# A transformer layer on one core: TensorE's steps regrouped by number kind, four buffers for the split FFN activations, and straight code in place of a loop

## The chip, the core and the metric

The kernel runs on one core of one Trainium2 chip. The metric is the device time of an execution in microseconds. Before the change the median of three runs is 1155.62 us (1153.6 to 1157.07).

## What is computed

x is 4 x 1024 tokens of width 512, in float32. Two sublayers follow each other, each with its residual and a layernorm:

```python
# attention: 16 query heads of 32, one key and value head, rope on the first 16 dims
q, k, v = x @ Wq, x @ Wk, x @ Wv
scores = einsum('bhqd,bkd->bhqk', rope(q), rope(k)) * hd ** -0.5 + mask   # 0 <= i - j < 128
x = layernorm(x + softmax(scores) @ v @ Wo + bo)
# FFN, weights rounded to float8_e4m3fn, inner width 1536
gate = silu((x @ q8(gate_w)) * gate_scale)
up = (x @ q8(up_w)) * up_scale
x = layernorm(x + ((gate * up) @ q8(down_w)) * down_scale)
```

## The kernel before

The 4096 tokens are cut into 16 groups of 256, each of two tiles of 128. All weights stay on chip. A float32 factor is mostly split into a high and a low part, so that a product becomes two or three products of lower cost. The work on a group is cut into named steps, and a step exists on each engine that has a part in it: for instance `S.a.r` is, on TensorE, the scores of tile a and four heads r (line 582), on ScalarE a copy of half of them (726), and on VectorE the merge with the other half (847) and the row maximum (850).

TensorE's steps, by the line of their products: XT transposes x (526); KV (538, 540) and Q.a (510 to 512) are the projections; KT and QT.a.r transpose keys and queries (558, 570); S.a.r are scores; PT.a.r transposes probabilities (595); PV.a multiplies them by the values (614); WO.a is the output projection (510 to 512); X1T.a transposes the first layernorm's result (633); G.i and U.i are gate and up for 128 of the 1536 inner columns (647, 648), 8 products each; DN.i is the down projection of the same columns (661), 4 products. XT, KT, QT, PT and X1T are transposes of float32 data; G, U and PV take 16-bit factors; the others are fp32r.

What lies between them on the other engines: E.a.r is the exponential (732), R.a.r the reciprocal (855), N.a.r GpSimd's normalisation (1030), which PT.a.r waits for; PM.a.r masks the transposed probabilities (VectorE, 867). QH.a splits the queries: ScalarE (706), then GpSimd (1024). A1.i (ScalarE 759, VectorE 909) and A2.i (VectorE 915) make the FFN's activation out of G.i and U.i, B.i (ScalarE 765, GpSimd 1039) splits it into `hid_hi` and `hid_lo` for DN.i. G.(i+2) waits for A2.i, since the sums of G and U have two buffers. LN and LNS are the first layernorm, YA, YS (VectorE 934 and 937, GpSimd 966 and 968) and YN (VectorE 943) the second. XB (GpSimd 996) adds the bias to x for the residual.

Nothing on the chip orders the steps but semaphores and each engine's own order, and that is written out by hand, in tables. `FIRST[engine]` is the order of the ramp, with the weights' steps among it: W, WE, WA (rounding of 36 chunks of FFN weights), C (their loads, on SyncE), SW. `ORDER[engine]` is the order of one period: `G.5:2` is G.5 of the group of age 2. Three groups are under way at a time, of age 0, 1 and 2. `run` (line 397 on) makes the program from them: the ramp, then the order for n = 3 by itself, then a loop of six rounds of two periods each, and two periods behind it without what isn't there:

```python
        def run(eng, name, step):
            order = order_of(name)
            ...
            with eng.Fori(0, PAIRS) as j:
                for n in (BEFORE, BEFORE + 1):
                    for age, s in order:
                        step(s, (j, n - age))
```

Inside the loop a wait's threshold is computed from the loop's register (`wait`, line 296). `HID` (3) is the number of buffers of `hid_hi` and `hid_lo`: ScalarE's B.i waits until DN.(i - HID) is through.

Of the kernel before, what the change touches and what calls it, by code (L numbers as in the profile page):

```python
# [61 lines left out]
HID = 3  # L62
# [27 lines left out]
        QT.1.3:1 G.6:0 S.1.0:1 U.6:0 DN.3:0 S.1.1:1 PV.0:1 S.1.2:1 G.7:0 U.7:0 DN.4:0 G.8:0 S.1.3:1 WO.0:1 U.8:0  # L90
        DN.5:0 XT:2 G.9:0 PT.1.0:1 U.9:0 DN.6:0 KV:2 PT.1.1:1 G.10:0 DN.7:0 PT.1.2:1 U.10:0 G.11:0 PT.1.3:1 Q.0:2 KT:2
        PV.1:1 DN.8:0 U.11:0 WO.1:1 QT.0.0:2 QT.0.1:2 DN.9:0 QT.0.2:2 QT.0.3:2 DN.10:0 S.0.0:2 DN.11:0 X1T.0:1 S.0.1:2
        X1T.1:1 S.0.2:2 G.0:1 S.0.3:2 U.0:1 PT.0.0:2 G.1:1 Q.1:2 PT.0.1:2 U.1:1 G.2:1 U.2:1 DN.0:1 G.3:1 U.3:1
        QT.1.0:2 QT.1.1:2 QT.1.2:2 QT.1.3:2 PT.0.2:2 G.4:1 U.4:1 PT.0.3:2 S.1.0:2 DN.1:1
    """,
    "scalar": """
        XT:0 W.0:0 W.1:0 KV:0 KH:0 SW.2:0 W.2:0 W.3:0 KT:0 QH.0:0 W.4:0 W.5:0 QT.0.0:0 QT.0.1:0 QT.0.2:0 QT.0.3:0
        W.6:0 S.0.0:0 W.7:0 S.0.1:0 E.0.0:0 S.0.2:0 W.8:0 SW.3:0 S.0.3:0 W.9:0 E.0.1:0 PT.0.0:0 E.0.2:0 W.10:0
        PT.0.1:0 W.11:0 E.0.3:0 QH.1:0 PT.0.2:0 W.12:0 W.13:0 PT.0.3:0 QT.1.0:0 QT.1.1:0 QT.1.2:0 QT.1.3:0 S.1.0:0
        W.14:0 O2.0:0 S.1.1:0 W.15:0 E.1.0:0 S.1.2:0 E.1.1:0 S.1.3:0 E.1.2:0 W.16:0 PT.1.0:0 XT:1 W.17:0 E.1.3:0  # L100
        PT.1.1:0 W.18:0 KH:1 W.19:0 PT.1.2:0 W.20:0 PT.1.3:0 QH.0:1 W.21:0 KT:1 W.22:0 O2.1:0 QT.0.0:1 QT.0.1:1 W.23:0
        W.24:0 QT.0.2:1 QT.0.3:1 X1T.0:0 S.0.0:1 W.25:0 X1T.1:0 S.0.1:1 E.0.0:1 W.26:0 A1.0:0 W.27:0 A1.1:0 B.0:0
# [28 lines left out]
        W.0:0 W.1:0 W.2:0 XB:0 QH.0:0 W.3:0 W.4:0 W.5:0 W.6:0 KV:0 W.7:0 N.0.0:0 W.8:0 N.0.1:0 W.9:0 N.0.2:0 W.10:0
# [969 lines left out]
```

## Time and profile before

| | |
|---|---|
| median of three runs | 1155.62 us |
| the profiled execution | 1145.59 us |
| its span, first to last instruction | 1143.8 us |
| mean granted clock of TensorE | 0.969 |
| busy: TensorE, VectorE, ScalarE, GpSimd | 92%, 76%, 63%, 51% |
| products and transposes on TensorE | 7969 |
| DMA, mean over the span | 28 GB/s |

An engine's share is its busy time over the span. For TensorE the granted clock counts too: 1.00 is its higher level, 2.4 GHz, 0.5 the lower, 1.2 GHz. Durations of products overlap, so the pace of a run of products is the distance between their starts. "issue" as the end of an idle time says that no other engine and no transfer released the engine.

### The profile page before, as it was taken

How to read it: one execution, taken by the hardware profiler on the slowest of the kernel's cores; microseconds unless marked ns; L12 is line 12 of the kernel's file. 1: busy time of each engine (PE TensorE's matmuls, PEld its weight loads, DVE VectorE, ACT ScalarE, POOL GpSimd, SP SyncE). 2: the span in 40 equal slices, each digit the busy share in tenths (PEclk: the TensorE clock that was granted, in tenths of full speed). 3: DMA queues.
4: the chain of work that ended last, by engine and by line, in shares of the span. 5: the costliest groups of instructions: out<-in, count | busy, mean ns of one | idle time of the engine just before them, and what ended most of it. 6: DMA issues, size and time to landing. Idle time of an engine off the chain costs nothing.

```text
span 1143.8 us, 23733 instructions
## 1 busy us (share of the span) xinstructions
PE 1052.3 (92%) x7969; PEld 852.7 (75%) x7969; DVE 874.6 (76%) x1665; ACT 718.4 (63%) x2029; POOL 583.0 (51%) x738
## 2 busy tenths in 40 slices
PE   3456898999999989998999999999999999999996
PEld 3344676787888778887778778888778878887875
DVE  5788898869787777868778776978778776877864
ACT  3776785656666755756566565666667566666622
...
DMA packets 30529, 31.78 MB, mean 28 GB/s; under 512 B 6680, under 2 KB 19376, under 8 KB 30384
## 3 DMA queue, kind: packets, MB, share of 16 engines
...
q14 instruction: 71, 0.58, 0.2%
...
## 4 chain that ended last, share of the span: by engine, by line
PE 38%; issue 30%; POOL 18%; DVE 9%; DMA 2%; ACT 2%; POOLq 1%; SPq 0%; DVEq 0%; ACTq 0%
POOL prob L1030 6%; PE gu L647 6%; PE gu L648 6%; PE down L661 5%; POOL hid_lo L1039 5%; PE turned L614 4%; PE pair L582 3%; POOL q_part L1024 2%; DMA out<-x 2%; POOL rstd L966 2%; PE pair L570 2%; POOL rstd L968 2%; PE turned L510 2%; PE turned L512 2%; PE turned L511 2%
## 5 line engine op out<-in xcount | busy, mean ns | idle before, releaser
L1039 POOL TENSOR_TENSOR hid_lo<-mlp_tmp,hid_hi 128x256 fp32r<-128x256 f32 x192 | 142.7, 746 | 249.9 <-ACT hid_hi L765 249.5
L1030 POOL TENSOR_TENSOR prob<-prob,recip 128x512 f32<-128x512 f32 x128 | 142.6, 1119 | 156.4 <-DVE recip L855 156.1
L732 ACT ACTIVATE prob<-prob,top 128x128 f32<-128x128 f32 x512 | 198.0, 390 | 21.8 <-DVE top L850 21.8
L647 PE MATMUL gu<-x1t_hi,gate_q 128*128 128x256 f16 x768 | 179.7, 274 | 19.1 <-issue 13.2
L647 PE MATMUL gu<-x1t_hi,up_q 128*128 128x256 f16 x768 | 180.4, 275 | 0.0
L648 PE MATMUL gu<-x1t_lo,up_q 128*128 128x256 f16 x768 | 180.2, 275 | 0.0
L648 PE MATMUL gu<-x1t_lo,gate_q 128*128 128x256 f16 x768 | 178.8, 273 | 0.0
L661 PE MATMUL down<-down_q,hid_hi 128*128 128x512 f32 x384 | 164.2, 428 | 1.0 <-POOL hid_lo L1039 1.0
L661 PE MATMUL down<-down_q,hid_lo 128*128 128x512 f32 x384 | 152.7, 398 | 0.0
L847 DVE COPY_PREDICATED prob<-seen_q,pair 128x512 f32<-128x512 uint8 x128 | 94.1, 735 | 68.8 <-ACT prob L726 67.2
L759 ACT ACTIVATE mlp_tmp<-gu,half_g 128x256 f32<-128x256 f32 x192 | 89.8, 468 | 86.6 <-PE gu L648 73.3
L726 ACT ACTIVATE prob<-pair,pos 128x512 f32<-128x512 f32 x128 | 87.6, 685 | 57.0 <-PE pair L582 55.1
L1024 POOL TENSOR_TENSOR q_part<-q_part 128x1024 f32<-128x1024 f32 x32 | 76.1, 2377 | 85.9 <-ACT q_part L706 85.9
L867 DVE TENSOR_TENSOR ptc<-pt,seen_h 128x1024 f16<-128x1024 f16 x128 | 106.6, 835 | 16.9 <-issue 15.1
L739 ACT ACTIVATE pt<-turned 128x512 f16<-128x512 f32 x128 | 75.6, 590 | 63.8 <-PE turned L595 63.6
L765 ACT ACTIVATE hid_hi<-mlp_tmp 128x256 fp32r<-128x256 f32 x192 | 79.0, 413 | 58.2 <-DVE mlp_tmp L915 50.7
L647 PEld LDWEIGHTS gu<-x1t_hi,gate_q 128*128 128x128 bf16 x768 | 75.1, 98 | 41.7 <-issue 22.1
L582 PE MATMUL pair<-k_stack,q_stack 128*128 128x256 f32 x512 | 91.5, 302 | 11.9 <-DVE prob L847 10.4
L582 PEld LDWEIGHTS pair<-k_stack,q_stack 128*128 128x128 f32 x512 | 73.6, 194 | 34.0 <-DVE prob L847 22.6
L909 DVE SCALAR_TENSOR_TENSOR mlp_tmp<-mlp_tmp,gu 128x256 f32<-128x256 f32 x192 | 78.5, 409 | 24.5 <-ACT mlp_tmp L759 24.4
L860 DVE SCALAR_TENSOR_TENSOR pt<-turned,pt 128x512 f16<-128x512 f32 x128 | 87.6, 684 | 12.6 <-ACT pt L739 12.6
L732 ACT ACTIVATION_READ_ACCUMULATOR prob<-prob,top 128x1 f32 x512 | 97.1, 190 | 0.0
...
## 6 DMA issues: line engine op xcount, KB each, us to landing
...
```

Source lines behind the costliest of these rows:

```text
L582: last = nc.tensor.matmul(pair[:, n // 2, (n % 2) * 2 * P:(n % 2 + 1) * 2 * P], q_stack[:, HQ * r + n, :], keys, start=True, stop=True)
L647: nc.tensor.matmul(gu[:, i % 2, u, :], w[:, i, c, :], x1t_hi[:, c, :], start=(c == 0), stop=False)
L648: last = nc.tensor.matmul(gu[:, i % 2, u, :], w[:, i, c, :], x1t_lo[:, c, :], start=False, stop=(c == DC - 1))
L661: last = nc.tensor.matmul(down[:, a, :], part[:, i % HID, a * P:(a + 1) * P], down_q[:, i, :], start=(i == 0 and n == 0), stop=(i == IC - ...
L726: nc.scalar.activation(prob_of[a][:, HQ * r:HQ * r + HQ, :], scores[:, :, 0, :], ACT.Identity, bias=pos[:, par, a, ROW - 1:ROW]).then_inc( ...
L732: last = nc.scalar.activation(prob_of[a][:, h, :], prob_of[a][:, h, :], ACT.Exp, bias=top[:, h:h + 1], accum_out=total_of[a][:, h:h + 1])
L759: nc.scalar.activation(tanh_t[:, i % 2, :], gu[:, i % 2, 0, :], ACT.Tanh, scale=half_g[:, i:i + 1]).then_inc(tanh_done[0], 1)
L847: nc.vector.copy_predicated(p4, seen_q[:].unsqueeze(1).broadcast_to([P, HQ, P]), scores[:, :, 1, :]).then_inc(s_merged[0], 1)
L867: nc.vector.tensor_tensor(ptc[:, r, :, :, :].rearrange("p u h n -> p (u h) n"), pt[:, r, :, :, :].rearrange("p u h n -> p (u h) n"), seen_ ...
L1024: nc.gpsimd.tensor_tensor(q_part_lo, q_rot.unsqueeze(2).broadcast_to([P, H, 2, HD]), q_part_hi, ALU.subtract).then_inc(q_split[0], 1)
L1030: nc.gpsimd.tensor_tensor(p4, p4, recip_of[a][:, HQ * r:HQ * r + HQ].unsqueeze(2) .broadcast_to([P, HQ, P]), ALU.mult).then_inc(normalised ...
L1039: nc.gpsimd.tensor_tensor(hid_lo[:, i % HID, :], hid_t[:, i % 2, :], hid_hi[:, i % HID, :].bitcast(F32), ALU.subtract).then_inc(hid_split[ ...
```

## The change

Three things. `HID` is 4, so B.i waits for DN.(i - 4). The loop is gone: every period is written out, with constants as the waits' thresholds. And all tables of `FIRST` and `ORDER` are in another order. The steps, their instructions and what they wait for are the same otherwise. (Lines behind the loop stand 8 lower in the changed file.)

```diff
-HID = 3
+HID = 4
...
 ORDER = {
     "tensor": """
-        G.5:2 U.5:2 DN.2:2 S.1.1:1 PV.0:1 S.1.2:1 G.6:2 U.6:2 WO.0:1 S.1.3:1 G.7:2 PT.1.0:1 DN.3:2 XT:0 U.7:2 DN.4:2
...
+        S.1.0:1 G.5:2 U.5:2 DN.2:2 S.1.1:1 PV.0:1 G.6:2 U.6:2 S.1.2:1 WO.0:1 S.1.3:1 G.7:2 PT.1.0:1 U.7:2 XT:0 G.8:2
...
-    BEFORE = AGES + 1
-    PAIRS = (GROUPS - BEFORE) // 2
-    assert TOKENS % T == 0 and PAIRS > 0 and x.shape[1] == D
+    assert TOKENS % T == 0 and GROUPS >= AGES and x.shape[1] == D
...
             for group, s in steps_of(FIRST[name]):
                 step(s, (None, group))
-            for n in range(RAMP, BEFORE):
-                peeled(n)
-            with eng.Fori(0, PAIRS) as j:
-                for n in (BEFORE, BEFORE + 1):
-                    for age, s in order:
-                        step(s, (j, n - age))
-            for n in range(BEFORE + 2 * PAIRS, GROUPS + AGES - 1):
+            for n in range(RAMP, GROUPS + AGES - 1):
                 peeled(n)
```

GpSimd, from B.0 and B.1 of a period on. Before:

```order
L1039 TENSOR_TENSOR hid_lo<-mlp_tmp,hid_hi 128x256 x2
L1030 TENSOR_TENSOR prob0<-prob0,recip0 128x512 x2
L1024 TENSOR_TENSOR q_part<-q_part 128x32x32
L1039 TENSOR_TENSOR hid_lo<-mlp_tmp,hid_hi 128x256
L1030 TENSOR_TENSOR prob0<-prob0,recip0 128x512
L966 TENSOR_TENSOR rstd2<-mean_var2,eps 128x1
L968 TENSOR_TENSOR rstd2<-rstd2,minus_half 128x1
L966 TENSOR_TENSOR rstd2<-mean_var2,eps 128x1
L968 TENSOR_TENSOR rstd2<-rstd2,minus_half 128x1
L1039 TENSOR_TENSOR hid_lo<-mlp_tmp,hid_hi 128x256
```

Now, from N.0.1 and N.0.2 on:

```order
L1022 TENSOR_TENSOR prob0<-prob0,recip0 128x512 x2
L1031 TENSOR_TENSOR hid_lo<-mlp_tmp,hid_hi 128x256 x2
L1016 TENSOR_TENSOR q_part<-q_part 128x32x32
L958 TENSOR_TENSOR rstd2<-mean_var2,eps 128x1
L960 TENSOR_TENSOR rstd2<-rstd2,minus_half 128x1
L1022 TENSOR_TENSOR prob0<-prob0,recip0 128x512
L958 TENSOR_TENSOR rstd2<-mean_var2,eps 128x1
L960 TENSOR_TENSOR rstd2<-rstd2,minus_half 128x1
L1031 TENSOR_TENSOR hid_lo<-mlp_tmp,hid_hi 128x256 x2
L988 TENSOR_TENSOR x1<-xin,bias_o 128x1024
```

`q_part` is QH.1, `prob0` behind it N.0.3, each pair of `rstd2` is YS.0 or YS.1, `hid_lo` B. Both B stand ahead of QH.1 now, and YS.0 ahead of N.0.3; XB (`x1<-xin`) has B.2 and B.3 ahead of it and KV is no longer there.

VectorE, from A2.2 to the end of the period. Before:

```order
L915 SCALAR_TENSOR_TENSOR mlp_tmp<-gu,half_gu,mlp_tmp 128x256
L867 TENSOR_TENSOR ptc<-pt,seen_h 128x1024
L934 BN_STATS stats2<-x1 128x6
L937 BN_AGGR mean_var2<-stats2 128x2
L867 TENSOR_TENSOR ptc<-pt,seen_h 128x1024
L860 SCALAR_TENSOR_TENSOR pt<-turned,pt 128x512
L867 TENSOR_TENSOR ptc<-pt,seen_h 128x1024
L909 SCALAR_TENSOR_TENSOR mlp_tmp<-mlp_tmp,gu 128x256
L943 TENSOR_SCALAR x1<-x1,mean_var2,rstd2 128x512 x2
L915 SCALAR_TENSOR_TENSOR mlp_tmp<-gu,half_gu,mlp_tmp 128x256
L860 SCALAR_TENSOR_TENSOR pt<-turned,pt 128x512
```

Now, from PT.0.2 on:

```order
L852 SCALAR_TENSOR_TENSOR pt<-turned,pt 128x512
L926 BN_STATS stats2<-x1 128x6
L929 BN_AGGR mean_var2<-stats2 128x2
L901 SCALAR_TENSOR_TENSOR mlp_tmp<-mlp_tmp,gu 128x256
L907 SCALAR_TENSOR_TENSOR mlp_tmp<-gu,half_gu,mlp_tmp 128x256
L859 TENSOR_TENSOR ptc<-pt,seen_h 128x1024
L935 TENSOR_SCALAR x1<-x1,mean_var2,rstd2 128x512
L859 TENSOR_TENSOR ptc<-pt,seen_h 128x1024
L935 TENSOR_SCALAR x1<-x1,mean_var2,rstd2 128x512
L852 SCALAR_TENSOR_TENSOR pt<-turned,pt 128x512
```

`gu,half_gu` is A2, `ptc` a mask (PM.0.x), `x1<-x1,mean_var2` YN. A2.3 stands behind three masks and both YN before, now ahead of two masks and both YN.

TensorE, the end of the period. Before, QT.1.1 and QT.1.2, then QT.1.3, PT.0.3 and S.1.0 with G.4 and U.4 (lines 647 and 648) in the places left out:

```order
L570 MATMUL pair<-ident,q_part 128x128 x8
...
L648 MATMUL gu<-x1t_lo,gate_q 128x256
L570 MATMUL pair<-ident,q_part 128x128 x4
L647 MATMUL gu<-x1t_hi,up_q 128x256
L648 MATMUL gu<-x1t_lo,up_q 128x256
...
L648 MATMUL gu<-x1t_lo,up_q 128x256
L595 MATMUL turned<-ident,prob0 128x128 x4
L582 MATMUL pair<-k_stack,q_stack 128x256 x4
L409 UNCONDITIONAL_BRANCH
```

Now, from the end of U.4 on:

```order
L640 MATMUL gu<-x1t_lo,up_q 128x256
L562 MATMUL pair<-ident,q_part 128x128 x4
L587 MATMUL turned<-ident,prob0 128x128 x4
L562 MATMUL pair<-ident,q_part 128x128 x8
L653 MATMUL down<-down_q,hid_hi 128x512
L653 MATMUL down<-down_q,hid_lo 128x512
L653 MATMUL down<-down_q,hid_hi 128x512
L653 MATMUL down<-down_q,hid_lo 128x512
L574 MATMUL pair<-k_stack,q_stack 128x256 x4
```

PT.0.3 (`prob0`) stood behind U.4 and all QT.1 and stands behind QT.1.1; DN.1 (lines 653) came in between QT.1.3 and S.1.0. The old order's period ends with S.1.0 and, in the loop, the branch.

## Rows read from the trace of the kernel before

**Rows 1.** The page: busy time and share of each engine.

```profile
PE 1052.3 (92%) x7969; PEld 852.7 (75%) x7969; DVE 874.6 (76%) x1665; ACT 718.4 (63%) x2029; POOL 583.0 (51%) x738
```

**Rows 2.** The windows; columns: length, busy PE, PEld, DVE, ACT, POOL, PEclk, DMA, GB/s.

```profile
0.00:122.00 122.00, 65.13 (x323) 48.37 (x324) 92.81 (x138) 78.29 (x170) 85.05 (x87) 0.79 0.35 101
122.00:216.00 94.00, 86.07 (x644) 68.45 (x643) 81.69 (x147) 68.31 (x191) 63.08 (x70) 0.99 0.08 26
216.00:279.00 63.00, 62.73 (x494) 51.62 (x492) 48.39 (x97) 40.67 (x120) 30.95 (x42) 1.00 0.03 11
```

**Rows 3.** TensorE's timeline, starts of S.1.0: start us, duration us.

```profile
279.10 0.36 PE L582 MATMUL pair<-k_stack,q_stack 128*128 128x256 f32 x1
...
343.02 0.36 PE L582 MATMUL pair<-k_stack,q_stack 128*128 128x256 f32 x1
...
406.87 0.36 PE L582 MATMUL pair<-k_stack,q_stack 128*128 128x256 f32 x1
...
475.42 0.36 PE L582 MATMUL pair<-k_stack,q_stack 128*128 128x256 f32 x1
...
1063.81 0.36 PE L582 MATMUL pair<-k_stack,q_stack 128*128 128x256 f32 x1
```

**Rows 4.** The waits: who for whom, us in total, times, longest.

```profile
PE gu L647 <- issue: 13.2, 5, 3.0
DVE ptc L867 <- issue: 15.1, 5, 3.1
PE turned L614 <- DVE ptc L867: 5.0, 1, 5.0
PE turned L614 <- issue: 0.3, 1, 0.3
```

**Rows 5.** TensorE's timeline, G.5 without a jump (344.02) and behind one (410.16).

```profile
344.02 0.28 PE L647 MATMUL gu<-x1t_hi,gate_q 128*128 128x256 f16 x1 [0.28 <-DVE mlp_tmp L915]
410.16 0.28 PE L647 MATMUL gu<-x1t_hi,gate_q 128*128 128x256 f16 x1 [2.57 <-issue]
```

**Rows 6.** The windows, just behind the first jump.

```profile
410.00:416.00 6.00, 5.35 (x32) 3.69 (x36) 4.40 (x4) 1.02 (x3) 3.49 (x2) 0.72 0.12 33
```

**Rows 7.** TensorE's timeline, S.1.2, G.6, U.6 and WO.0 of one group.

```profile
349.54 0.74 PE L582 MATMUL pair<-k_stack,q_stack 128*128 128x256 f32 x4
350.12 0.28 PE L647 MATMUL gu<-x1t_hi,gate_q 128*128 128x256 f16 x1
351.66 0.27 PE L647 MATMUL gu<-x1t_hi,up_q 128*128 128x256 f16 x1
352.12 0.39 PE L511 MATMUL turned<-wo_lo,o_hi 128*128 128x512 f32 x1
352.35 0.40 PE L512 MATMUL turned<-wo_hi,o_lo 128*128 128x512 f32 x1
```

**Rows 8.** Timelines of TensorE (Q.1, PT.0.3) and GpSimd, one group and two undisturbed operations.

```profile
464.00 0.39 PE L512 MATMUL pair<-wq_hi,xt_lo 128*128 128x512 f32 x1
475.07 0.60 PE L595 MATMUL turned<-ident,prob 128*128 128x128 f32 x4
467.88 2.35 POOL L1024 TENSOR_TENSOR q_part<-q_part 128x1024 f32<-128x1024 f32 x1 [1.45 <-ACT q_part L706]
470.89 1.49 POOL L1030 TENSOR_TENSOR prob<-prob,recip 128x512 f32<-128x512 f32 x1
472.34 0.70 POOL L966 TENSOR_TENSOR rstd<-mean_var,eps 128x1 f32<-128x1 f32 x1
473.12 0.55 POOL L968 TENSOR_TENSOR rstd<-rstd,minus_half 128x1 f32<-128x1 f32 x1
443.67 0.20 POOL L966 TENSOR_TENSOR rstd<-mean_var,eps 128x1 f32<-128x1 f32 x1
454.67 1.04 POOL L1030 TENSOR_TENSOR prob<-prob,recip 128x512 f32<-128x512 f32 x1
```

**Rows 9.** VectorE's timeline, the mask beside N.0.3.

```profile
470.25 1.23 DVE L867 TENSOR_TENSOR ptc<-pt,seen_h 128x1024 f16<-128x1024 f16 x1
```

More of the change, by code:

```diff
@@ L90 @@
[L90 to L94, printed above, removed]
+        XT:0 KV:0 KT:0 Q.0:0 QT.0.0:0 QT.0.1:0 QT.0.2:0 QT.0.3:0 S.0.0:0 S.0.1:0 S.0.2:0 PT.0.0:0 S.0.3:0 PT.0.1:0
@@ new lines @@
+        Q.1:0 PT.0.2:0 QT.1.0:0 PT.0.3:0 QT.1.1:0 QT.1.2:0 QT.1.3:0 S.1.0:0 PV.0:0 S.1.1:0 S.1.2:0 WO.0:0 S.1.3:0
+        PT.1.0:0 XT:1 PT.1.1:0 KV:1 PT.1.2:0 Q.0:1 KT:1 PT.1.3:0 PV.1:0 QT.0.0:1 QT.0.1:1 WO.1:0 QT.0.2:1 QT.0.3:1
+        X1T.0:0 S.0.0:1 X1T.1:0 S.0.1:1 G.0:0 U.0:0 G.1:0 S.0.2:1 U.1:0 G.2:0 PT.0.0:1 U.2:0 S.0.3:1 G.3:0 U.3:0
+        PT.0.1:1 Q.1:1 G.4:0 DN.0:0 U.4:0 PT.0.2:1 G.5:0 U.5:0 QT.1.0:1 QT.1.1:1 DN.1:0 PT.0.3:1 QT.1.2:1 QT.1.3:1
+        G.6:0 DN.2:0 U.6:0 S.1.0:1 PV.0:1 G.7:0 U.7:0 S.1.1:1 DN.3:0 DN.4:0 S.1.2:1 WO.0:1 S.1.3:1 G.8:0 U.8:0 DN.5:0
@@ L98 @@
[L98 to L102, printed above, removed]
@@ new lines @@
+        W.14:0 W.15:0 O2.0:0 S.1.1:0 E.1.0:0 S.1.2:0 W.16:0 E.1.1:0 S.1.3:0 E.1.2:0 PT.1.0:0 XT:1 E.1.3:0 W.17:0
+        PT.1.1:0 W.18:0 KH:1 PT.1.2:0 W.19:0 W.20:0 KT:1 PT.1.3:0 QH.0:1 W.21:0 O2.1:0 QT.0.0:1 QT.0.1:1 W.22:0 W.23:0
+        W.24:0 QT.0.2:1 QT.0.3:1 KV:1 X1T.0:0 S.0.0:1 W.25:0 X1T.1:0 S.0.1:1 E.0.0:1 A1.0:0 E.0.1:1 B.0:0 A1.1:0
+        S.0.2:1 W.26:0 A1.2:0 PT.0.0:1 S.0.3:1 E.0.2:1 A1.3:0 PT.0.1:1 B.1:0 E.0.3:1 W.27:0 QH.1:1 B.2:0 W.28:0
+        PT.0.2:1 A1.4:0 W.29:0 QT.1.0:1 B.3:0 QT.1.1:1 A1.5:0 PT.0.3:1 QT.1.2:1 QT.1.3:1 W.30:0 A1.6:0 B.4:0 W.31:0
@@ new lines @@
+        S.1.0:1 W.32:0 O2.0:1 A1.7:0 S.1.1:1 E.1.0:1 B.5:0 B.6:0 S.1.2:1 W.33:0 E.1.1:1 S.1.3:1 A1.8:0 W.34:0 PT.1.0:1
+        XT:2 E.1.2:1 PT.1.1:1 E.1.3:1 A1.9:0 B.7:0 PT.1.2:1 A1.10:0 KH:2 B.8:0 PT.1.3:1 QH.0:2 B.9:0 KT:2 O2.1:1
+        QT.0.0:2 A1.11:0 W.35:0 QT.0.1:2 B.10:0 QT.0.2:2 QT.0.3:2 S.0.0:2 B.11:0 X1T.0:1 X1T.1:1 S.0.1:2 E.0.0:2 KV:2
+        S.0.2:2 E.0.1:2 A1.0:1 PT.0.0:2 S.0.3:2 E.0.2:2 A1.1:1 E.0.3:2 PT.0.1:2 B.0:1 B.1:1 A1.2:1 QH.1:2 A1.3:1 B.2:1
+        PT.0.2:2 QT.1.0:2 QT.1.1:2 QT.1.2:2 QT.1.3:2 PT.0.3:2
@@ new lines @@
+        WE.12:0 SW.3:0 WA.12:0 WE.13:0 PM.0.2:0 PT.0.3:0 PM.0.3:0 WE.14:0 WA.13:0 WE.15:0 S.1.0:0 WA.14:0 O3.0:0
+        S.1.1:0 WE.16:0 WA.15:0 S.1.2:0 R.1.0:0 LN1.0:0 WE.17:0 R.1.1:0 S.1.3:0 WA.16:0 LNS.0:0 PT.1.0:0 R.1.2:0 XT:1
+        R.1.3:0 WE.18:0 WE.19:0 WA.17:0 PT.1.1:0 KV:1 KH:1 PM.1.0:0 WE.20:0 PM.1.1:0 WA.18:0 PT.1.2:0 WA.19:0 Q.0:1
+        PT.1.3:0 PM.1.2:0 PM.1.3:0 WA.20:0 WE.21:0 WA.21:0 WE.22:0 O3.1:0 WE.23:0 LN2.0:0 WE.24:0 WA.22:0 WA.23:0
+        LN1.1:0 LNS.1:0 WE.25:0 WA.24:0 LN2.1:0 X1T.0:0 S.0.0:1 X1T.1:0 S.0.1:1 A1.0:0 A2.0:0 R.0.0:1 WA.25:0 WE.26:0
@@ L129 @@
+        PM.1.3:1 A2.9:0 Q.0:2 WE.35:0 A1.10:0 O3.1:1 A1.11:0 LN2.0:1 A2.10:0 WA.35:0 LN1.1:1 LNS.1:1 A2.11:0 LN2.1:1
+        S.0.0:2 X1T.0:1 X1T.1:1 S.0.1:2 R.0.0:2 Y.0:0 S.0.2:2 Y.1:0 R.0.1:2 A1.0:1 PT.0.0:2 S.0.3:2 PM.0.0:2 A2.0:1
+        YA.0:0 A1.1:1 R.0.2:2 A2.1:1 Q.1:2 A1.2:1 PT.0.1:2 A2.2:1 R.0.3:2 YA.1:0 YS.0:0 A1.3:1 PM.0.1:2 YS.1:0
+        PT.0.2:2 YN.0:0 YN.1:0 PM.0.2:2 A2.3:1 PT.0.3:2
     """,
     "gpsimd": """
[L131 removed]
@@ new lines @@
+        S.1.3:1 R.1.2:1 PT.1.0:1 XT:0 A1.7:2 A2.7:2 PT.1.1:1 PM.1.0:1 A1.8:2 KV:0 KH:0 PM.1.1:1 A2.8:2 R.1.3:1
+        PT.1.2:1 PM.1.2:1 Q.0:0 LNS.0:1 PT.1.3:1 PM.1.3:1 A1.9:2 A2.9:2 A1.10:2 O3.1:1 A2.10:2 A1.11:2 A2.11:2 LN2.0:1
+        S.0.0:0 LN1.1:1 LNS.1:1 S.0.1:0 LN2.1:1 X1T.0:1 S.0.2:0 R.0.0:0 X1T.1:1 Y.0:2 Y.1:2 YA.0:2 R.0.1:0 S.0.3:0
+        A1.0:1 A2.0:1 PT.0.0:0 A1.1:1 A2.1:1 R.0.2:0 Q.1:0 YA.1:2 PT.0.1:0 YS.0:2 A1.2:1 A2.2:1 R.0.3:0 PM.0.0:0
+        PT.0.2:0 YS.1:2 A1.3:1 A2.3:1 PM.0.1:0 YN.0:2 PM.0.2:0 YN.1:2 PT.0.3:0
```

91 lines of the change are left out of this document (36 added, 55 removed).

## The prediction

> **What bounds the kernel now.** I read the page first, then the windows by stage, then TensorE's own timeline, then the waits. On the page TensorE is busy 92% of the span [rows 1]; the next, VectorE, stands at 76%. The windows say where the missing 8% lies: until 122 us TensorE is busy 65.1 us of 122 at a mean granted clock of 0.79, between 122 and 216 us it is at 92%, and from 216 us, where the repeated order begins, at 99.6% [rows 2]. So in the steady part a microsecond of TensorE's work or waiting is a microsecond of the end, and the other engines count only where TensorE waits for them.
>
> The repeated order has one S.1.0 for each group, so the starts of that step are a clock for the steady part. From 343.02 to 406.87 a group takes 63.85 us, from 406.87 to 475.42 it takes 68.55 [rows 3]. All twelve periods together, 279.10 to 1063.81, take 784.71; twelve short ones would take 12 x 63.86 = 766.3. **18.4 us are lost in the long ones.** The waits show what they have in common: TensorE (line 647) and VectorE (line 867) each have exactly five idle stretches that end with "issue", 13.2 and 15.1 us in all [rows 4]. The loop runs six times and so jumps back five times. At the first jump, behind S.1.0 at 406.87, TensorE starts G.5 after 2.57 us idle [rows 5], and the window 410 to 416 has a granted clock of 0.72 where that of a straight group has 1.00 [rows 2, 6]: part of those 6 us ran at the lower of the two levels. Nothing on another engine releases these stretches.
>
> **The loop goes.** Five jumps at (784.71 - 766.3)/5 = 3.7 us each, stall and lowered clock together, all on TensorE's own path: **-18.4 us**. Bounds: if the lowered clock comes back elsewhere, only the pure stalls go, 13.2 us [rows 4]; at most the whole 18.4. Entering and leaving the loop costs nothing that I can see: the S.1.0 before the loop (279.10) to the first within it (343.02) is a 63.92 us period, a normal one [rows 3]. The register arithmetic for waits inside the loop sits in the sequencers and is gone as well; since the period outside the loop is the same as inside, I price it at 0.
> The Trainium skill ("Runtime: NRT & Kernel Launch", Instruction fetch mechanics) says that fetching ahead is purely sequential and that a taken branch whose target isn't in the fetched window stalls for a DMA fetch. The trace agrees: apart from the five on line 647, TensorE's products show one "issue" of 0.3 us in the whole span [rows 4], though the first 279 us are straight code.
>
> **Products of one kind together.** Kinds are 16-bit products (G, U, PV), transposes (XT, KT, QT, PT, X1T) and the rest (fp32r). Going round the repeated order of TensorE once, the kind changes 48 times before and 38 times now; runs of fp32r products fall from 16 to 10. What one costs: 16-bit products start every 0.11 us (350.12 to 351.66 is 14 of them), fp32r ones every 0.23 (352.12 to 352.35). From the last pair of U to the second product of WO, 351.66 to 352.12, is 0.46 us, against 2 x 0.11 + 0.23 = 0.45 [rows 7]. So a border costs about 0.01, a run of fp32r with its two borders 0.02, and six fewer save some 0.1 us a group: 16 x 0.1 = **-1.6 us**. Bounds 0 and -3. The reordering by kind is small by itself; what it does to the waits is more.
>
> **The wait ahead of G.5 goes.** Each group, G.5 waits for VectorE's A2.3 (line 915), which the old order puts behind two masks and both YN: S.1.0 to G.5 is 343.02 to 344.02, 1.00 us, where the same pair elsewhere takes 349.54 to 350.12, 0.58 [rows 5, 7]. In the new VectorE order A2.3 stands ahead of PM.0.1, PM.0.2 and both YN, four operations earlier, while TensorE gets to G.5 no earlier. Thirteen groups at 0.42: **-5.5 us**. Late next in that place is S.1.0 itself, which now follows QT.1.3 with only DN.1 between and needs ScalarE's copy of it; S.0.0 stands as close behind QT.0.3 in both orders, so I price it at 0.
>
> **A new wait at PT.0.3.** The new GpSimd order puts YS.0 (two small operations) ahead of N.0.3, and the TensorE order brings PT.0.3, which needs N.0.3, forward from behind U.4 and all QT to behind QT.1.1. Worked out on the group at 464 us. Q.1's last product starts 464.00, so the next slot is 464.23. In the new order six G/U of 8 starts (0.87), four transposing steps of 4 (taken at the same 0.11 a start, 0.44) and DN.0 of 4 fp32r starts (0.93) stand between: 464.23 + 5.2 + 1.8 + 0.9 = 472.15, against 475.07 before [rows 7, 8]. GpSimd: its QH.1 ends 470.23, because it idles 1.45 us for ScalarE's half of that step; B.1 now fits ahead of it in that idle time. Then YS.0 and N.0.3. YS.0 is 1.3 us (472.34 to 473.67) or 0.8 where its first half takes 0.20 in place of 0.70 (443.67), N.0.3 is 1.49 or 1.04 (454.67) [rows 8]. N.0.3 ends between 470.23 + 0.8 + 1.04 = 472.1 and 470.23 + 1.3 + 1.49 = 473.0. TensorE waits between 0 and 0.9 us; I take 0.4, the middle, since in the new order both kinds of VectorE operation lie beside it. Thirteen groups: **+5.2 us**, bounds 0 and +11.7. Queued behind that wait are QT.1.2, QT.1.3 and S.1.0, and all shift with it.
> The long durations have a cause in the trace: N.0.3 takes 1.49 us (470.89) and VectorE's mask ptc 1.23 (470.25) exactly where they overlap [rows 8, 9]. The skill's page "SBUF — State Buffer" (Who interferes with whom) has it that a VectorE instruction with two SBUF inputs shuts out a reading GpSimd one for its whole length. By that rule the new place of N.0.3, with a mask near it, would get it the long duration each time and the sum +11.7; by the undisturbed rows it would get 0.
>
> **Four buffers.** B.i on ScalarE may now run one DN later. Before, TensorE's DN stands at least five other steps behind the U of its number throughout the repeated order, so it doesn't wait for the split. By itself 0; it is what lets three or four DN stand together. The copied bytes and the number of instructions stay.
>
> **The first 216 us and the end.** TensorE has the same products there in another order, and chunks, XB, KV and x loads move on SyncE and GpSimd (x of group 2 now stands behind the last chunk). The first 216 us hold 57 + 8 = 65 us in which TensorE is idle [rows 2], so they could shift by several us either way: the old order's wait of line 614 for a mask alone is 5.0 us [rows 4]. I take 0, bounds -5 and +6. The end from the last DN (1134.12) to the last store is a chain of small steps that stays: 0.
>
> **Sum** against the profiled execution's 1145.59 us: -18.4 - 1.6 - 5.5 + 5.2 + 0 = **-20.3 us**. That execution lies 10 us, 0.9%, under the median of the three runs, 1155.62; I take the same difference off the median: **1135.3 us**. A difference of under 0.3%, 3.5 us, can't be told from none.
>
> **Rivals.**
> (a) No wait at PT.0.3 and nothing else new: -25.5 and perhaps 3 from the ramp, 1127 to 1130. For it: N.0.3 may be through at 472.1, before it is needed. Against: beside VectorE's masks GpSimd has the long durations [rows 8, 9]. Chance 0.25.
> (b) New waits eat more than half of the gain: 0.9 us at PT.0.3 (+11.7) and +5 in the ramp, with only the pure stalls of the loop saved (-13.2): -13.2 - 1.6 - 5.5 + 11.7 + 5 = -3.6, 1152. A part of it, 1142 to 1152, has a chance of 0.17.
> (c) Slower: straight code stalls where it crosses from one fetched block into the next. The loop's body was already straight for two groups, 128 us at a time, and the first 279 us have no such stall, which speaks against it [rows 3, 4]; for it is only that TensorE's code is now 2.6 times as long. Each stall would cost what one jump does, 3.7 us. With 5 the loop's gain is gone; from 6 on the other terms (-1.9) are spent too and the kernel is slower; 8 give -20.3 + 29.6 = +9.3, 1165. Chance 0.03. The skill's page named first says in the same section that crossing a block costs one step of a DMA tail and is mostly hidden; that puts it at nothing.
> (d) No change that can be told, since jumps cost the same in another form: 1153 to 1158. Against: the five stalls stand at the five jumps and nowhere else. Chance 0.03.
> The forecast itself, 1131 to 1141, has 0.52.
>
> **Numbers.** The likeliest case gives 1135.3. To leave out no more than 2 in 10 the range takes in (a) down to 1125 and (b) up to 1147. Faster by over 0.3%: 0.52 + 0.25 + 0.17 less what (b) holds above 1152, 0.93; within: 0.04; slower: 0.03.
>
> **What would show it.** No idle stretch over 1 us that ends in "issue" on TensorE behind 216 us; S.1.0 (line 574 there) at even steps of 63.4 to 64.0 us with the clock at 1.00; G.5 0.6 us behind S.1.0; PT.0.3 (line 587) waiting for GpSimd line 1022 by 0 to 0.9 us; the first S.1.0 of group 3 near 279. I am wrong if periods stay above 65, if "issue" shows up inside straight code, or if the start of the steady part moves by more than 6 us.

## The result: 1124.4 us against 1154.65, a ratio of 0.9735

The changed kernel takes 1124.4 us (median of 4 runs, 1122.56 to 1126.19), the kernel before 1154.65 in the same comparison (4 runs, 1153.6 to 1157.07). The ratio is 0.9735, with a 95% interval from 0.9709 to 0.9761: 30.3 us less. Forecast were 1135.3 us and a range from 1125.0; the kernel is quicker than that, if only just. The two profiled executions stand closer together: 1123.07 us after, 1145.59 before, 22.5 apart. Where the other 8 us are is most of what follows.

**The profile after.** The page, to read beside [rows 1]: busy time of the engines, and the chain that ended last.

```profile
PE 1046.3 (93%) x7969; PEld 856.4 (76%) x7969; DVE 862.3 (77%) x1665; ACT 704.9 (63%) x2029; POOL 573.4 (51%) x738
...
PE 86%; DVE 8%; POOL 2%; issue 2%; ACT 1%; SPq 0%; DMA 0%; POOLq 0%; DVEq 0%; ACTq 0%
```

The same 7969 products. The chain of work that ended last is now TensorE's own for 86% of the span, with 2% of "issue". Before, the page had it like this:

```profile
PE 38%; issue 30%; POOL 18%; DVE 9%; DMA 2%; ACT 2%; POOLq 1%; SPq 0%; DVEq 0%; ACTq 0%
```

The windows, in stages like those of [rows 2], then one whole period and the end behind the last S.1.0 (columns as there):

```profile
0.00:121.30 121.30, 67.75 (x321) 49.16 (x321) 87.90 (x137) 76.75 (x165) 79.35 (x85) 0.77 0.37 99
121.30:216.00 94.70, 84.53 (x627) 66.73 (x626) 83.83 (x143) 67.51 (x191) 66.40 (x78) 0.98 0.08 24
216.00:284.00 68.00, 66.09 (x512) 54.52 (x511) 51.73 (x105) 41.28 (x123) 32.67 (x45) 0.97 0.05 18
347.64:410.82 63.18, 63.18 (x500) 52.51 (x499) 49.15 (x100) 40.73 (x123) 30.75 (x41) 1.00 0.06 18
1042.85:1121.30 78.45, 69.06 (x537) 55.68 (x536) 47.46 (x95) 30.18 (x87) 27.65 (x39) 0.96 0.06 21
```

In the steady part TensorE is busy 63.18 of 63.18 us at a granted clock of 1.00. The stage ahead of it has become longer: the fourth S.1.0 starts at 284.44, where it started at 279.10.

TensorE's timeline, some starts of S.1.0 (line 574 now), to read beside [rows 3], and the first product of G.5 beside [rows 5]:

```profile
284.44 0.34 PE L574 MATMUL pair<-k_stack,q_stack 128*128 128x256 f32 x1
...
347.64 0.70 PE L574 MATMUL pair<-k_stack,q_stack 128*128 128x256 f32 x4
348.19 0.28 PE L639 MATMUL gu<-x1t_hi,gate_q 128*128 128x256 f16 x1
...
1042.85 0.35 PE L574 MATMUL pair<-k_stack,q_stack 128*128 128x256 f32 x1
```

All twelve periods together take 1042.85 - 284.44 = 758.41 us, 63.20 each, and they lie between 63.15 and 63.23: no long one is left. Against 784.71 that is 26.3 less, which splits into 18.4 of the jumps and 12 x 0.66 = 7.9 of shorter periods. The ramp takes 5.3 more, the end (78.45 against 79.99) 1.5 less: -18.4 - 7.9 + 5.3 - 1.5 = -22.5, the whole difference of the spans. G.5 follows S.1.0 by 0.55 us, where it was 1.00.

The waits of TensorE from 300 to 1000 us, all that are listed, longest in total first (who for whom, us in total, times, longest; PEld is TensorE's weight load):

```profile
PEld gu L639 <- issue: 13.8, 44, 0.4
PEld pair L562 <- issue: 4.7, 11, 0.4
PEld pair L574 <- ACT q_stack L708: 2.6, 11, 0.2
PEld turned L587 <- POOL prob L1022: 2.5, 11, 0.2
PEld turned L606 <- issue: 2.3, 11, 0.2
```

No product (PE) is listed with a wait, only weight loads are, with 0.4 us at most. The two waits that a step of the new order brings show as the third and fourth line: S.1.0 for ScalarE's q_stack, PT.0.3 (line 587) for GpSimd's N.0.3 (line 1022).

### The profile page after: what moved, and what is told of

It reads as the page before. It is cut to its first block, busy times and chain, and to the rows that moved or that the text cites. A ratio compares the mean times of both kernels' runs of the same rounds, so it can differ in the third digit from the quotient of the medians.

```text
span 1121.3 us, 22259 instructions
## 1 busy us (share of the span) xinstructions
PE 1046.3 (93%) x7969; PEld 856.4 (76%) x7969; DVE 862.3 (77%) x1665; ACT 704.9 (63%) x2029; POOL 573.4 (51%) x738
## 4 chain that ended last, share of the span: by engine, by line
PE 86%; DVE 8%; POOL 2%; issue 2%; ACT 1%; SPq 0%; DMA 0%; POOLq 0%; DVEq 0%; ACTq 0%
PE down L653 15%; PE gu L639 15%; PE gu L640 14%; PE turned L606 6%; PE pair L574 5%; PE turned L587 5%; PE pair L562 5%; PE pair L502 3%; PE pair L503 3%; PE pair L504 3%; PE turned L503 3%; PE turned L504 3%; PE turned L502 3%; PE pair L530 2%; DVE stage L782 1%
## 5 line engine op out<-in xcount | busy, mean ns | idle before, releaser
L1022 POOL TENSOR_TENSOR prob<-prob,recip 128x512 f32<-128x512 f32 x128 | 135.2, 1057 | 209.5 <-DVE recip L847 209.0
L653 PE MATMUL down<-down_q,hid_hi 128*128 128x512 f32 x384 | 160.1, 417 | 0.0
L907 DVE SCALAR_TENSOR_TENSOR mlp_tmp<-gu,half_gu,mlp_tmp 128x256 f32<-128x256 f32 x192 | 92.6, 482 | 35.0 <-POOL hid_lo L1031 30.4
L1016 POOL TENSOR_TENSOR q_part<-q_part 128x1024 f32<-128x1024 f32 x32 | 80.5, 2514 | 71.6 <-ACT q_part L698 71.6
L859 DVE TENSOR_TENSOR ptc<-pt,seen_h 128x1024 f16<-128x1024 f16 x128 | 96.9, 758 | 1.0
```

Source lines behind the costliest of these rows:

```text
L653: last = nc.tensor.matmul(down[:, a, :], part[:, i % HID, a * P:(a + 1) * P], down_q[:, i, :], start=(i == 0 and n == 0), stop=(i == IC - ...
L859: nc.vector.tensor_tensor(ptc[:, r, :, :, :].rearrange("p u h n -> p (u h) n"), pt[:, r, :, :, :].rearrange("p u h n -> p (u h) n"), seen_ ...
L907: nc.vector.scalar_tensor_tensor(out=hid_t[:, i % 2, :], in0=gu[:, i % 2, 1, :], scalar=half_gu[:, i:i + 1], in1=silu_t[:, i % 2, :], op0= ...
L1022: nc.gpsimd.tensor_tensor(p4, p4, recip_of[a][:, HQ * r:HQ * r + HQ].unsqueeze(2) .broadcast_to([P, HQ, P]), ALU.mult).then_inc(normalised ...
```

## The experiments

"Period" is the distance between starts of S.1.0 from the fourth on, "ramp" the start of the fourth. Periods of straight code repeat within 0.08 us (in e6 all but the last), so a single profile tells them; times are compared only where several runs stand behind both.

**The loop and the tables, one at a time** (one chip, with the kernel before between 1148.84 and 1156.43, median 1153.45).

The changed kernel with the loop back (HID 4 and new tables stay):

```diff
-            for n in range(RAMP, GROUPS + AGES - 1):
-                peeled(n)
+            for n in range(RAMP, BEFORE):
+                peeled(n)
+            with eng.Fori(0, PAIRS) as j:
+                for n in (BEFORE, BEFORE + 1):
+                    ...
```

> The changed kernel with the loop put back (six rounds of two groups, five jumps back), its tables and four buffers kept. The two profiled executions differ by 22.5 us, the medians by 30.3. Theory 1: the missing 8 us are the jumps', which cost an ordinary execution about 5.2 us each and the profiled one 3.7; then this kernel is 26 us over the changed kernel of the same chip, about 1150. Theory 2: the jumps cost 3.7 each everywhere and the reordering gives more than the trace shows; then it is 18 us over, about 1143. In the profile the period is 63.2 us without a jump and 66 to 68.5 with one.

The kernel before without the loop, the same edit the other way round, tables and HID 3 as they were:

> The kernel before with nothing changed but the loop, which is written out. Theory 1: 26 us under before (ratio 0.977), about 1129; theory 2: 18.4 us under (0.984), about 1136. Both: every period 63.86 us, G.5 still 1.00 us behind S.1.0, start of the steady part at 279.

The first kernel of these with three rounds of four groups in place of six of two, so with two jumps back (the factors in the waits' thresholds and in the addresses double with it):

```diff
-    PAIRS = (GROUPS - BEFORE) // 2
+    PAIRS = (GROUPS - BEFORE) // 4
...
-                for n in (BEFORE, BEFORE + 1):
+                for n in range(BEFORE, BEFORE + 4):
```

> The changed kernel with a loop of three rounds of four groups: two jumps in place of five. If a jump is what costs, theory 1 has it 10.4 us over the changed kernel and theory 2 7.4. If instead the loop's register arithmetic costs, it stands as high as the kernel with six rounds.

The changed kernel itself, on the same chip:

> The changed kernel once more, on the same chip as the other three, as their base. Both theories: ratio 0.973 to 0.974 to before, no idle stretch of over 1 us that ends in issue behind 216 us, period 63.2.

| kernel | jumps | median us | ratio to before, 95% | period without a jump |
|---|---|---|---|---|
| e1: new tables, loop | 5 | 1153.28 | 0.9997 (0.9982 to 1.0013) | 63.27 |
| e3: new tables, loop of four | 2 | 1136.3 | 0.9859 (0.983 to 0.9888) | 63.29 |
| e4: new tables, no loop | 0 | 1125.3 | 0.9762 (0.9737 to 0.9787) | 63.22 |
| e2: old tables, no loop | 0 | 1129.49 | 0.9801 (0.9776 to 0.9826) | 63.86 |

With the old tables the loop costs 1153.45 - 1129.49 = 24.0 us, 4.8 a jump. With the new ones it costs 28.0, 5.6 a jump, and two jumps cost 11.0, 5.5 each: the price goes by the jumps, and the registers' arithmetic within the loop costs under 0.1 us a period (63.29 against 63.22). The tables, with the fourth buffer, give 1125.3 - 1129.49 = -4.2 us without the loop and nothing with it. A jump can hit the new order twice, as e1's timeline of TensorE shows at the first one:

```profile
413.89 0.38 PE L582 MATMUL pair<-k_stack,q_stack 128*128 128x256 f32 x1 [2.24 <-issue]
...
420.02 0.40 PE L614 MATMUL turned<-pt,v_parts 128*32 128x512 f16 x4 [2.22 <-DVE ptc L867]
```

First S.1.0 stands still behind the branch; then PV.0 waits for the last mask, PM.0.3, which the new VectorE order has behind S.1.0's own step, so that it inherits the delay. The windows of the two periods beside this jump, and of the last period, which no jump touches (columns as in [rows 2]):

```profile
348.22:413.89 65.67, 63.43 (x499) 52.49 (x499) 50.32 (x102) 41.46 (x124) 31.27 (x42) 1.00 0.07 23
413.89:479.49 65.60, 63.37 (x499) 52.54 (x499) 50.23 (x98) 40.03 (x121) 29.69 (x40) 1.00 0.04 14
1006.45:1069.72 63.27, 63.27 (x499) 52.51 (x499) 49.19 (x101) 40.75 (x123) 30.56 (x41) 1.00 0.06 19
```

So this jump costs 2.40 + 2.33 = 4.7 us with the clock at 1.00. The second wait is 2.2 us at two of the five jumps and under 1 us at the others.

**What a jump costs, and why the profile showed less.** Two more profiles of the unchanged kernel before.

> The kernel before, for a second profile of it. If its first profile was an unusually quick execution (1145.59 us against 1153 to 1157 unprofiled), this one is near 1153 and its five jumps together cost 23 to 26 us in the periods in place of 18.4, with the rest the same. If the jumps cost 18.4 again, the difference lies elsewhere, in the ramp or in the clock.

> The kernel before, profiled a third time. If the profiled executions of a looped kernel are systematically quicker than the ordinary ones (1145.59 and 1147.87 so far, ordinary 1148.8 to 1157.4), this one takes 1145 to 1150 us, and the twelve periods from the fourth S.1.0 on lose 18 to 22 us against 63.86 each. If the two were chance, it lies near the median, 1152 to 1156, with 24 us or more lost in the five jumps.

The first took 1147.87 us and loses 19.2 in the jumps, the second 1151.91 and loses 21.5 (787.86 for twelve periods, less 766.3). So neither "always quicker" nor "24 to 26 in the jumps" held. The windows of the five periods that hold a jump say more than the sums. First the profile of before that the prediction used, then that of e14:

```profile
406.87:475.42 68.55, 65.49 (x501) 52.96 (x500) 52.20 (x100) 41.78 (x122) 31.16 (x42) 0.98 0.06 18
539.32:607.92 68.60, 65.28 (x501) 52.87 (x500) 52.13 (x100) 41.79 (x122) 31.12 (x42) 0.98 0.05 18
671.78:738.13 66.35, 63.85 (x501) 52.12 (x500) 50.05 (x100) 41.79 (x122) 31.28 (x42) 1.00 0.06 19
801.99:868.36 66.37, 63.70 (x502) 52.13 (x500) 50.08 (x100) 41.80 (x122) 31.30 (x42) 1.00 0.06 19
932.22:999.94 67.72, 65.23 (x502) 53.34 (x500) 50.02 (x100) 41.77 (x122) 31.27 (x42) 0.97 0.05 18
```

```profile
410.05:478.59 68.54, 65.48 (x501) 52.90 (x500) 52.17 (x100) 41.81 (x122) 31.15 (x42) 0.98 0.06 18
542.44:611.01 68.57, 65.54 (x501) 52.95 (x500) 52.21 (x100) 41.80 (x122) 31.15 (x42) 0.98 0.06 18
674.89:741.25 66.36, 63.67 (x502) 52.09 (x500) 50.08 (x100) 41.82 (x122) 31.27 (x42) 1.00 0.06 19
805.12:873.71 68.59, 65.52 (x501) 53.10 (x500) 52.27 (x100) 41.82 (x122) 31.13 (x42) 0.98 0.05 18
937.59:1006.25 68.66, 65.25 (x502) 52.84 (x500) 52.26 (x100) 41.81 (x122) 31.14 (x42) 0.98 0.06 18
```

With the old order a jump has two prices. Where the granted clock stays at 1.00 it is 66.36 - 63.86 = 2.5 us; where the clock falls behind it, 68.57 - 63.86 = 4.7. The clock fell at three of five jumps in the first profile (the last of them at a price of 3.9), at three in the second, at four in the third. Five times 4.7 would be 23.6, close to the 24.0 that e2 measures, but it is not shown that in ordinary executions the clock falls at every jump. These leave no timeline, only their mean granted clock. In the 29 ordinary ones of the kernel before, beside the experiments, it lies between 0.960 and 0.968 (median 0.963), in the four of e2 at 0.967. That is a loss of 0.037 x 1153.5 = 42.7 us of full clock against 0.033 x 1129.5 = 37.3. The 5.4 us between them are about three times the 1.8 that one fall adds to TensorE's busy time (65.48 against 63.67 in the rows above). By this estimate, which two roundings of the clock blur by about 1 us, two to four of the five jumps have a fall, as in the profiles. That makes 17 to 21 us and leaves 3 to 7 of the 24.0 without a cause. Nor does the clock alone set the time: e14, at 0.960, took 1151.91 us, and the five ordinary executions at 0.960 took 1154.55 to 1156.43. Profiled executions don't always lose less, though: e3's two jumps cost 1135.91 - 1122.98 = 12.9 us between the profiled executions and 11.0 between the medians.

The other part of what sets the profiles of the kernel before apart is chance in the ramp, which in e14 took 3.2 us more than in the first profile (282.26 against 279.10). Here the clock is in it as well: its mean from 122 to 216 us was 0.99 in the first and 0.94 in e14.

```profile
122.00:216.00 94.00, 87.10 (x623) 69.02 (x624) 79.15 (x144) 67.80 (x192) 62.64 (x70) 0.94 0.07 21
```

**The wait ahead of G.5.** The kernel before without the loop (e2), and one step moved on VectorE:

```diff
-        ... A1.3:1 YN.0:2 YN.1:2 A2.3:1 PT.0.3:0
+        ... A1.3:1 A2.3:1 YN.0:2 YN.1:2 PT.0.3:0
```

> The old tables written out straight, with one step moved: A2.3 on VectorE directly behind A1.3, ahead of both YN. The prediction's term: G.5 no longer waits, 0.58 us behind S.1.0 in place of 1.00, and the period falls from 63.86 to 63.44. Rival: another wait behind it takes the place (PT.0.3's split on VectorE is 0 us later, the YN are 0.5 later); then the period stays over 63.7.

The period is 63.42 against 63.86: 0.44 us, and G.5 starts 0.56 behind S.1.0. The one execution took 1124.19 us, where the profiled ones of the changed kernel took 1123.07 and 1122.98, with one word moved in the old tables.

**The fourth buffer.** The changed kernel with `HID = 3`:

> The changed kernel with three buffers in place of four. If the fourth buffer is only what lets the DN stand together, ScalarE's B.i waits now for DN.(i - 3), B.6 and B.7 above all, which stand ahead of DN.3 and DN.4; A2.8 and G.10 follow late, and the period is 64 to 67. If it costs nothing, it stays at 63.2.

Periods of 65.23 us, 2.0 more, and 1151.95 us in all. From 300 to 1000 us, the wait of ScalarE's B (line 757) for DN, and the two waits in which products are held up:

```profile
ACT hid_hi L757 <- PE down L653: 55.2, 22, 3.6
...
PE pair L502 <- DVE k_part L815: 9.5, 11, 0.9
PE pair L574 <- DVE prob L839: 7.4, 11, 0.7
```

The same wait in the old order with its three buffers (e2); the changed kernel lists none:

```profile
ACT hid_hi L757 <- PE down L653: 2.7, 11, 0.2
```

Neither product held up is a DN. That ScalarE's B waits for the buffer is shown, 5.0 us a period; the way from there is argued from the engines' orders: what is queued behind B on ScalarE comes late, then VectorE's part of it, then TensorE's next Q.0 and S. In the old order the wait is 0.2 us a period on ScalarE, and no wait of TensorE points at it. The old tables with four buffers were not run.

**The new wait at PT.0.3.** The changed kernel with GpSimd's YS.0 and N.0.3 exchanged:

```diff
-        QH.1:0 YS.0:2 N.0.3:0 YS.1:2 B.2:1
+        QH.1:0 N.0.3:0 YS.0:2 YS.1:2 B.2:1
```

> The changed kernel with N.0.3 ahead of YS.0 on GpSimd, as in the old tables. The prediction had PT.0.3 wait 0.4 us for N.0.3; the trace of the changed kernel shows 0.15. With the step moved the wait is gone and the period 63.05, if YS.0 being 1.0 later costs nothing; it stays 63.2 if PT.0.3 then waits for something else.

Periods of 63.03 against 63.22: the wait was worth 0.19 us. GpSimd's timelines say why it wasn't more. In the changed kernel, QH.1, YS.0, N.0.3:

```profile
403.85 2.37 POOL L1016 TENSOR_TENSOR q_part<-q_part 128x1024 f32<-128x1024 f32 x1 [0.21 <-ACT q_part L698]
406.17 0.65 POOL L958 TENSOR_TENSOR rstd<-mean_var,eps 128x1 f32<-128x1 f32 x1
406.89 0.55 POOL L960 TENSOR_TENSOR rstd<-rstd,minus_half 128x1 f32<-128x1 f32 x1
407.41 1.04 POOL L1022 TENSOR_TENSOR prob<-prob,recip 128x512 f32<-128x512 f32 x1
```

and with the two exchanged:

```profile
407.72 1.49 POOL L1022 TENSOR_TENSOR prob<-prob,recip 128x512 f32<-128x512 f32 x1
```

with VectorE beside it, in the same kernel:

```profile
407.35 0.97 DVE L859 TENSOR_TENSOR ptc<-pt,seen_h 128x1024 f16<-128x1024 f16 x1
408.24 0.68 DVE L852 SCALAR_TENSOR_TENSOR pt<-turned,pt 128x512 f16<-128x512 f32 x1
```

In the changed kernel the mask lies from 405.79 to 406.76, so it is YS.0 that stands beside it, and N.0.3 comes behind, at 1.04 us; it ends 408.45 and PT.0.3 starts 408.51. Put ahead, N.0.3 overlaps the mask and takes 1.49, yet ends 409.21 where PT.0.3 starts 409.90: there is 0.69 us to spare. The Trainium skill's page "SBUF — State Buffer" (Who interferes with whom) says that a VectorE instruction with two SBUF inputs shuts out a reading GpSimd one; the mask is such an instruction, and the durations agree with it in direction: 0.60 us of overlap (407.72 to 408.32) made N.0.3 0.45 us longer.

**Kind borders alone.** The prediction priced them at 1.6 us. The first attempt moved four DN in the changed kernel's TensorE order, for 44 changes of kind and 14 runs of fp32r products a period in place of 38 and 10:

```diff
-        S.1.0:1 G.5:2 U.5:2 DN.2:2 ... U.7:2 XT:0 G.8:2 U.8:2 PT.1.1:1 DN.3:2 KV:0 DN.4:2 DN.5:2 PT.1.2:1 Q.0:0 DN.6:2 G.9:2
+        S.1.0:1 G.5:2 DN.2:2 U.5:2 ... U.7:2 DN.3:2 XT:0 G.8:2 DN.4:2 U.8:2 PT.1.1:1 KV:0 DN.5:2 PT.1.2:1 Q.0:0 G.9:2 DN.6:2
...
```

> The changed kernel with DN.2, DN.3, DN.4 and DN.6 each moved by one or a few steps on TensorE, so that the kind changes 44 times in a period in place of 38 and there are 14 runs of fp32r products in place of 10, with no chain brought closer. Prediction's price: 0.02 us a run, the period rises from 63.20 to 63.28. Rival: a border costs 0.1 us or more (that the reordering by kind is itself the gain): 63.6 or more.

Periods of 64.80, 1.58 more, but not by the borders: DN.4 had been the cover between KV and Q.0, and the waits now have a line of 11.8 us in 11 groups, 1.1 each, for VectorE's k_part. So this run says nothing of borders. The second attempt kept DN.4 and DN.5 in place and moved two steps, for 41 changes and 12 runs:

```diff
-        U.8:2 PT.1.1:1 DN.3:2 KV:0 DN.4:2 DN.5:2 PT.1.2:1 Q.0:0 DN.6:2 G.9:2 PT.1.3:1
+        DN.3:2 U.8:2 PT.1.1:1 KV:0 DN.4:2 DN.5:2 PT.1.2:1 Q.0:0 G.9:2 DN.6:2 PT.1.3:1
...
```

> The changed kernel with DN.3 moved between G.8 and U.8 and DN.6 behind G.9 on TensorE: 41 changes of kind in place of 38, 12 runs of fp32r products in place of 10, and KV and Q.0 keep DN.4 and DN.5 between them (its lack cost the last such kernel 1.3 us a period). At 0.02 us a run the period is 63.24; at 0.08 a run, which is what the last one leaves after its waits, 63.36; if each change of kind cost 0.1 us, 63.5.

Periods of 63.60, 0.38 more, and all of it in one place, from PT.1.2 to Q.0 (0.74 in place of 0.35). VectorE has A1.8 ahead of KV, so U.8, one DN later, made k_part late:

```profile
433.73 0.29 DVE L815 TENSOR_TENSOR k_part<-k_part 128x128 f32<-128x128 f32 x1 [0.38 <-ACT k_part L693]
...
434.17 0.48 PE L502 MATMUL pair<-wq_hi,xt_hi 128*128 128x512 f32 x1
```

Q.0 starts 0.15 us behind its end, and in the changed kernel 0.17 (432.40 to 432.57): there, it seems, it is on the verge. The steps at the new borders change by -0.08 (G.8), -0.08 (G.9), +0.08 (KV) and +0.07 (DN.6), which is 0.00 together; all steps but PT.1.2 add up to 0.02. At the prediction's price the two runs more would be 0.04. Borders by themselves cost nothing that this can tell.

**Transposing steps side by side.** In the old order X1T.1 and PT.0.0 follow each other and take 0.56 us each from start to start, in the new one they stand apart and take 0.35 and 0.36. The kernel of e5 with S.0.3 between them:

```diff
-        X1T.1:1 PT.0.0:0 S.0.3:0 DN.11:2 ...
+        X1T.1:1 S.0.3:0 PT.0.0:0 DN.11:2 ...
```

> The tables of before without the loop and with A2.3:1 moved (periods 63.42 us), and now S.0.3:0 stands between X1T.1:1 and PT.0.0:0 on TensorE, so that the two transposing steps no longer follow each other. The kind changes more often than before (transposes, fp32r, transposes, fp32r). Theory: in the new order X1T.1 and PT.0.0 are each 0.20 us shorter because they stand apart (0.56 and 0.56 there against 0.35 and 0.36), and this is the rest of the steady gain; then this kernel's period is 63.42 - 0.40 + at most 0.1 = 63.0 to 63.1 us. Rival: the steps are short in the new order for another reason (the fourth buffer, what ScalarE and VectorE do beside them); then the period stays at 63.4. If kind borders cost anything, two more of them raise it above 63.4.

The period rose to 63.69. S.0.3 now waits 0.52 us for VectorE, as TensorE's timeline shows, and PT.0.0 behind it takes 0.36:

```profile
388.79 0.60 PE L625 MATMUL turned<-ident,x 128*128 128x128 f32 x4
389.90 0.74 PE L574 MATMUL pair<-k_stack,q_stack 128*128 128x256 f32 x4 [0.52 <-DVE prob L839]
390.48 0.60 PE L587 MATMUL turned<-ident,prob 128*128 128x128 f32 x4
```

X1T.1, S.0.3 and PT.0.0 start at 388.79, 389.90 and 390.48. In e5 the order of the two later ones is the other way round:

```profile
389.57 0.60 PE L625 MATMUL turned<-ident,x 128*128 128x128 f32 x4
390.13 0.63 PE L587 MATMUL turned<-ident,prob 128*128 128x128 f32 x4
390.68 0.73 PE L574 MATMUL pair<-k_stack,q_stack 128*128 128x256 f32 x4
...
390.68 0.53 PEld L574 LDWEIGHTS pair<-k_stack,q_stack 128*128 128x128 f32 x4 [0.17 <-DVE prob L839]
```

In both kernels S.0.3 starts 1.11 us behind X1T.1, with PT.0.0 between them or not. What holds it is VectorE's merge of S.0.2 (line 839 here, 847 in the kernel before), first in e5 and then in e13:

```profile
389.90 0.72 DVE L839 COPY_PREDICATED prob<-seen_q,pair 128x512 f32<-128x512 uint8 x1
```

```profile
389.13 0.72 DVE L839 COPY_PREDICATED prob<-seen_q,pair 128x512 f32<-128x512 uint8 x1
```

It ends at 390.62 and 389.85, and S.0.3 starts 0.06 and 0.05 us behind that. So the theory of neighbours fails. The two steps looked long because S.0.3 behind them was held; of that wait the trace of e5 lists only the 0.17 us of S.0.3's weight load. In the new order DN.10 and DN.11 stand between X1T.1 and S.0.3: there line 839 ends at 391.77 and S.0.3 starts at 393.18, 1.4 us later, held by nothing. Two transposing steps that nothing holds take 0.35 + 0.36 = 0.71, so this wait was worth 1.11 - 0.71 = 0.40 us a period. With it the periods add up: 63.86 - 0.44 - 0.40 + 0.19 = 63.21 for the changed kernel (63.20 measured), and 63.02 without the wait at PT.0.3 (63.03 in e7).

**Old ramp, new order.** The changed kernel with the `FIRST` tables of before, adjusted to what the new `ORDER` leaves to the ramp, and then the same with GpSimd's exchange of e7:

> The ramp of the old tables with the repeated order, the four buffers and the straight code of the changed kernel (on GpSimd, B.4, N.1.0, N.1.1, B.5, N.1.2 are added at the ramp's end, which the new order no longer starts with). In the profiles the third S.1.0 period starts at 279 to 282 us with the old ramp and at 284 to 286 with the new one. If the new ramp itself costs these 4 us, this kernel is 4 us under the changed one (ratio to before 0.972 against 0.976), its period 63.2. If the difference is only how executions fall out, it ends where the changed kernel does.

> The same with N.0.3 ahead of YS.0 on GpSimd: 12 to 13 periods at 63.03 in place of 63.20, so 2 us under the kernel with the old ramp alone, and the fastest of all, about 6 us under the changed kernel.

The edit replaces the tables of `FIRST` whole; on TensorE it reads, at its end:

```diff
-        ... PT.0.2:2 DN.1:1 QT.1.0:2 QT.1.1:2 G.4:1 QT.1.2:2 QT.1.3:2 U.4:1 PT.0.3:2
+        ... QT.1.0:2 QT.1.1:2 QT.1.2:2 QT.1.3:2 PT.0.2:2 G.4:1 U.4:1 PT.0.3:2 DN.1:1
```

They take 1119.7 us (1117.83 to 1120.78; ratio 0.9703, 0.9681 to 0.9725) and 1118.0 (1116.27 to 1118.64; ratio 0.9687, 0.9663 to 0.9712) against 1153.93 on that chip. The ramp ends at 280.82 and 281.40, the periods are 63.22 and 63.03. The second is the fastest kernel of the case: 6 to 7 us under the changed one by the medians (1124.4 and 1125.3, on other chips), and 0.5% to 0.75% by the ratios.

## Why the prediction missed

**The loop: the right place, the wrong size, and this is the step that failed.** It said 5 x 3.7 = -18.4 with "at most the whole 18.4". Measured in ordinary executions are -24.0 with the old tables. The 3.7 was the mean over jumps of 2.5 and of 4.7 in one execution, and the trace it came from held both: of the five long periods two are over 68.5, two about 66.4 and one is 67.7. By these rows the bound should have been 5 x 4.7 = 23.6. The sentence that took the same difference off the median made it worse: of the 10 us by which the profiled execution lay under the median, 5.6 are what it had lost less in these very jumps (18.4 against 24.0), and the change removes them. The difference doesn't carry over then. It goes: the changed kernel's profiled execution lies 1.3 us under its median, where before it was 10. Of the 10.9 us between forecast and result 8.7 are this difference, and 2.2 are the sum itself, -20.3 against the -22.5 of the two profiled executions. The mechanism itself (TensorE standing still at five jumps, and a lowered clock behind some) holds in every trace of a kernel with the loop. The page "Runtime: NRT & Kernel Launch" (Instruction fetch mechanics) of the Trainium skill has it that straight code is fetched ahead and that crossing from one block into the next is mostly hidden. The trace agrees: 12 periods within 0.08 us of each other.

**Kinds: nothing, not -1.6.** It lay in the bounds.

**A term that the prediction doesn't have: S.0.3's wait for VectorE, 0.40 us a period.** The prediction priced the order of TensorE by kinds and by the waits that the trace names. S.0.3 was held in the old order as well, for VectorE's line 839 (e5 and e13), and DN.10 and DN.11 now stand ahead of it. Twelve periods make -4.8 us.

**The wait ahead of G.5: right.** 0.42 forecast, 0.44 measured by itself (e5).

**PT.0.3: the right wait, half the size.** 0.4 forecast, 0.19 measured (e7): 2.5 us in thirteen groups instead of 5.2, since N.0.3 had its short duration in the new place.

**Four buffers: 2.0 us a period to the new order** (e6). The prediction named the part, not the size. Its 0 for the old order is not tested; no wait of TensorE there speaks against it.

**The ramp: +5.3 between the two profiles, at the end of its bounds** (-5 to +6), not 0. By single profiles 3.4 to 3.6 us of it are the tables' own: by so much the old ramp before the new order ends earlier (280.82 in e9; 284.20 in e4, 284.44 in the changed kernel). That they cost something is firm: the old ramp ended anywhere from 279.10 to 282.26, the new one never before 283.69, and e9's median lies 4.7 to 5.6 us under the changed kernel's. The rest is chance.

**The end: 1.5 us less, not 0.**

In ordinary executions of one chip the sum is -24.0 for the loop and -4.2 for everything else, -28.2; forecast were -18.4 and -1.9. By the profiles the periods give -5.3 for G.5, -4.8 for S.0.3 and +2.3 for PT.0.3, against the measured -7.9. What should be seen in the new profile was seen (no idle "issue" over 1 us, G.5 0.55 behind S.1.0, PT.0.3 held by line 1022), but for the periods, 63.2 and not 63.4 to 64.0, and the fourth S.1.0, 5.3 later than said. Of the rivals, (a) came nearest with 1127 to 1130, but for another reason than the one it gave. (b), (c), stalls in straight code, and (d) fell.

**Open.** Why the clock falls at some jumps and not at others, and what makes up the 24.0 us of ordinary executions beyond the 17 to 21 that the two prices give.
